# An experts layer that visits all eight experts for every token, against one that gathers each expert's own tokens

**Profiler page.** One profiled execution on the slowest core, in us unless ns is written; L12 is line 12 of the kernel. 1 busy time (PEld: TensorE's weight loads), 2 busy tenths in 40 slices (PEclk: granted clock), 3 DMA queues, 4 the chain that ended last, 5 costly groups with the idle time before them and its releaser, 6 DMA issues. The chain is left out here.

```text
span 2418.4 us, 36154 instructions
## 1 busy us (share of the span) xinstructions
PE 2066.8 (85%) x11680; PEld 1359.0 (56%) x11704; DVE 1674.9 (69%) x4331; ACT 1129.9 (47%) x2486; POOL 721.9 (30%) x1100
## 2 busy tenths in 40 slices
PE   6698999988998897667775898799699979999998
PEld 3344788764555455432333455588334338777888
DVE  5666777696675575779998665557679856666655
ACT  2254455543665453445552344422367734444433
POOL 0332688852110531048885331110211010000010
PEclk8599999996897699879997798799689979999989
DMA  8321000004210420000003220000511110000000
GB/s 341 98 57 28 1 1 1 1 1 131 54 45 19 118 59 8 1 1 0 1 1 97 76 49 14 1 1 1 175 37 44 35 44 1 1 1 1 1 1 18
DMA packets 60122, 94.59 MB, mean 39 GB/s; under 512 B 11361, under 2 KB 33185, under 8 KB 58785
## 3 DMA queue, kind: packets, MB, share of 16 engines
q1 hardware_dynamic: 29360, 55.29, 6.8%
q0 software_dynamic: 29952, 36.45, 6.2%
q10 hardware_dynamic: 624, 0.54, 0.1%
HBM read 65.50 MB, written 31.29 MB: 40 GB/s over the span
## 5 line engine op out<-in xcount | busy, mean ns | idle before, releaser
L1008 DVE TENSOR_REDUCE m<-banks 128x1 f32<-128x512 f32 (+3 forms) x512 | 272.4, 583 | 95.2 <-PE banks L1172 54.4
L1140 ACT ACTIVATE p<-banks 128x512 f32<-128x512 f32 (+3 forms) x512 | 234.3, 523 | 103.2 <-PE banks L1218 58.6
L1448 DVE TENSOR_REDUCE m<-banks 128x2 f32<-128x308 f32 x384 | 166.5, 475 | 128.9 <-PE banks L1772 74.0
L1170 PE MATMUL banks<-K,Qf 32*128 32x512 f32 (+2 forms) x512 | 182.4, 515 | 14.9 <-PEq L332 10.1
L2648 POOL TENSOR_TENSOR h_lo<-eh,h_hi 128x512 fp32r<-128x512 f32 x128 | 164.9, 1298 | 65.4 <-ACT h_hi L2713 62.2
L1216 PE MATMUL banks<-Q,K 32*128 32x512 f32 (+2 forms) x512 | 154.5, 504 | 15.0 <-ACT p L1140 13.1
L3332 PE MATMUL banks<-hc,w_start 128*128 128x512 f32 x256 | 126.1, 615 | 45.9 <-POOL hc L3268 45.9
L1716 ACT ACTIVATE p<-banks 128x512 f32<-128x512 f32 x240 | 132.5, 599 | 61.1 <-PE banks L1823 36.9
L2932 PEld LDWEIGHTS banks<-w_ffn,eh 128*128 128x128 f32 x1120 | 150.3, 196 | 15.5 <-DVE eh L2858 3.7
L3268 POOL TENSOR_TENSOR hc<-sh,cb 128x1024 f32<-128x1024 f32 x64 | 153.1, 2392 | 18.3 <-ACT cb L3291 9.1
L2932 PE MATMUL banks<-w_ffn,eh 128*128 128x128 f32 x1120 | 151.1, 280 | 3.4 <-DVE eh L2858 3.4
(11 more groups left out here) (446 smaller groups left out, 5068.2 us busy)
## 6 DMA issues: line engine op xcount, KB each, us to landing
Qf<-stack_q_plain POOLq DMA_DIRECT2D x48, 256.0 KB, 3.0
Qf<-stack_q_masked POOLq DMA_DIRECT2D x32, 256.0 KB, 3.0
K<-stack_k_self POOLq DMA_DIRECT2D x32, 256.0 KB, 3.1
w_ffn<-ffn_dram SPq DMA_DIRECT2D x1, 6144.0 KB, 35.2
stack_q_plain<-q_hi SPq DMA_DIRECT2D x24, 256.0 KB, 3.0
stack_q_masked<-q_hi SPq DMA_DIRECT2D x16, 256.0 KB, 2.9
stack_k_self<-k_hi SPq DMA_DIRECT2D x16, 256.0 KB, 3.7
K<-stack_k_ctx POOLq DMA_DIRECT2D x48, 80.0 KB, 2.7
```

The source lines that it names most:

```text
L1008: ins = dve.reduce_max(k.m[:, t, h:h + 1], bank[:, 0:(t + 1) * P if k.kind == "page" else S], AX)
L1140: nc.scalar.activation(k.p[:, x % PBUFS, q0:S], score_banks[x % 3][:, q0:S], ACT.Exp).then_inc(sem("exp_done"), 1)
L1170: last = pe.matmul(bank[:, 0:width], k.Qf[rows, n % k.nq, t * P:(t + 1) * P], k.K[rows, n % k.nks, 0:width], start=True, stop=True)
L1448: dve.reduce_max(k.m[:, t:t + 2, h], first_banks[c % 3][:].rearrange("p (a k) -> p a k", a=2)[:, :, 0:S2], AX).then_inc(sem("max_done"), 1)
```

**Timings so far.**

| what | value |
|---|---|
| median of three runs | 2414.49 us |
| span of the profiled execution | 2418.4 us |
| TensorE busy, over the whole span | 2066.8 us (85%) |
| VectorE, ScalarE, GpSimd busy, over the whole span | 1674.9, 1129.9, 721.9 us |
| VectorE, one product on 128x512 (lines 2684, 2685) | 684, 691 ns |
| ScalarE, one tanh on 128x512 (line 2728) | 600 ns |
| GpSimd, one low part on 128x512 (line 2648) | 1298 ns |

**Reference program.**

```python
def _L0_ffn_ref(x, router_w, gate_w, up_w, down_w):
    ...
    logits = xf @ router_w.T
    probs = jax.nn.softmax(logits, axis=-1)
    topk_p, topk_i = jax.lax.top_k(probs, TOP_K)
    topk_p = topk_p / topk_p.sum(axis=-1, keepdims=True)

    def body(out, inputs):
        e, gw, uw, dw = inputs
        sel = topk_i == e
        mask = sel.any(axis=-1)
        w_tok = (topk_p * sel).sum(axis=-1)
        cnt = mask.sum().astype(xf.dtype)
        mean_w = jnp.where(cnt > 0, w_tok.sum() / jnp.maximum(cnt, 1.0), 0.0)
        h = jax.nn.silu(xf @ gw.T) * (xf @ uw.T)
        eo = h @ dw.T
        out = out + mask[:, None].astype(xf.dtype) * eo * mean_w
        return (out, None)
...
    x = x + _L0_ffn_ref(_layernorm(x, axis=-1), L0_ffn_router_w, L0_ffn_gate_w, L0_ffn_up_w, L0_ffn_down_w)
```

**Patch.** The routing stays, and then each token's two picks get a place in a list that is sorted by expert and padded to whole tiles of 128 rows, at most 39 tiles. The normalized rows are stored in HBM; GpSimd gathers each tile's 128 rows by index, TensorE transposes them and multiplies by the weights of the one expert of the tile, at a column offset held in a register and in plain float32. Each tile's result is stored in HBM, and after the last one 32 gathers fetch the results back, two for each tile of tokens, which VectorE scales and adds to `x`. Router and experts become one block, semaphores are taken from a pool that is used again in each block, and the gate and up weights of this layer lie one after the other and no longer interleaved.

```diff
+PICKED = 2 * B * QT
+FULL_SLOTS, SLOTS, PACKED = (2 * B * S + E8 * (P - 1)) // P, 40, 8
+XGS, YS, HS, XTS = 4, 4, 2, 3
...
-    FFN0[f"w{_e}"] = (2 * 512, lambda i, e=_e: in_turn(i["L0_ffn_gate_w"][e].T, i["L0_ffn_up_w"][e].T))
+    FFN0[f"w{_e}"] = (2 * 512, lambda i, e=_e: side_by_side(i["L0_ffn_gate_w"][e].T, i["L0_ffn_up_w"][e].T))
...
+    "slot0": (SLOTS, lambda: np.broadcast_to(P * np.arange(SLOTS), (P, SLOTS))),
+    "octal": (SLOTS, lambda: np.broadcast_to(8.0 ** (np.arange(SLOTS) % PACKED), (P, SLOTS))),
+    "row": (1, lambda: np.arange(P)[:, None]),
+}
+SLOTB = {
...
+        self.rows = nc.dram_tensor("rows", (B * QT * P, P), F32, kind="Internal").ap()
+        self.results = nc.dram_tensor("results", (FULL_SLOTS * P, P), F32, kind="Internal").ap()
...
-    def vector(dve, ch):
+    def vector(dve, ch, slots):
...
+        slots()
...
-        ch.link(dve.tensor_tensor(flat(net.coef), k.pair[:, 1], over(k.one[:], 1, n), ALU.mult))
...
+def vector_slots(net, dve, ch, k, count_bank, rank_bank, index_bank):
+    w, sem, r = net.w, net.sem, k.router
+    picked = r.picks[:].rearrange("p i n e -> p e (i n)")
+    ch.link(dve.tensor_copy(k.taken[:], picked))
+    dve.tensor_tensor_scan(k.sums[:].rearrange("p e j -> p (e j)"), w("runs"), k.taken[:].rearrange("p e j -> p (e j)"), 0.0, ALU.mult, ALU.add).then_inc(sem("sums_ready"), 1)
+    dve.wait_ge(sem("counts_done"), 1)
+    ch.link(dve.tensor_scalar(k.padded_i[:], count_bank[:, 0:E8], float(P - 1), None, ALU.add))
+    ch.link(dve.tensor_scalar(k.padded_i[:], k.padded_i[:], -P, None, ALU.bitwise_and))
+    ch.link(dve.tensor_copy(k.padded[:], k.padded_i[:]))
+    ch.link(dve.tensor_tensor_scan(k.end[:], w("ones")[:, 0:E8], k.padded[:], 0.0, ALU.mult, ALU.add))
+    ch.link(dve.tensor_tensor(k.base[:], k.end[:], k.padded[:], ALU.subtract))
+    dve.wait_ge(sem("ranks_done"), 1)
+    ranks = rank_bank[:, 0:E8 * PICKED].rearrange("p (e j) -> p e j", e=E8)
+    ch.link(dve.tensor_tensor(k.at[:], ranks, over(k.base[:], 2, PICKED), ALU.add))
+    ch.link(dve.tensor_tensor(k.at[:], k.at[:], picked, ALU.mult))
+    ch.link(dve.reduce_sum(k.pos[:], k.at[:].rearrange("p e j -> p j e"), AX))
+    ch.link(dve.tensor_copy(k.pos_i[:], k.pos[:]))
+    dve.tensor_scalar(k.parts_i[:, 0], k.pos_i[:], P - 1, None, ALU.bitwise_and)
+    ch.link(dve.tensor_scalar(k.parts_i[:, 1], k.pos_i[:], 7, None, ALU.logical_shift_right))
+    ch.link(dve.tensor_copy(k.parts[:], k.parts_i[:]))
+    ch.link(dve.tensor_tensor(k.slot[:, :, 0], over(w("lanes")[:, 0:SLOTS], 1, PICKED), over(k.parts[:, 1], 2, SLOTS), ALU.is_equal))
+    for i in range(2):
+        own = slice(B * QT * i, B * QT * (i + 1))
+        last = dve.tensor_tensor(k.slot[:, own, 1], k.slot[:, own, 0], w("first_row").rearrange("p (n s) -> p n s", s=SLOTS), ALU.mult)
+    ch.link(last)
+    dve.tensor_scalar(k.slot[:, :, 0], k.slot[:, :, 0], w("row"), None, ALU.mult).then_inc(sem("slots_ready"), 1)
+    for j in range(PICKED):
+        last = dve.tensor_scalar(k.lane[:, j], w("lanes"), k.parts[:, 0, j:j + 1], None, ALU.is_equal)
+        if j % 4 == 3:
+            last.then_inc(sem("lanes_ready"), 1)
+    ch.link(dve.tensor_tensor(k.over[0:1], over(w("slot0")[0:1], 2, E8), over(k.end[0:1], 1, SLOTS), ALU.is_ge))
+    ch.link(dve.reduce_sum(k.expert[0:1], k.over[0:1], AX))
+    ch.link(dve.scalar_tensor_tensor(k.expert[0:1], k.expert[0:1], float(E8 - 1), w("octal")[0:1], ALU.min, ALU.mult))
+    ch.link(dve.reduce_sum(k.wordsf[0:1], k.expert[0:1].rearrange("p (g k) -> p g k", k=PACKED), AX))
+    dve.tensor_copy(k.words[0:1], k.wordsf[0:1]).then_inc(sem("words_ready"), 1)
+    dve.wait_ge(sem("index_done"), 1)
+    ch.link(dve.reduce_sum(k.rows[:], index_bank[:, 0:2 * SLOTS].rearrange("p (a s) -> p s a", a=2), AX))
+    dve.tensor_copy(k.index[:], k.rows[:]).then_inc(sem("index_ready"), 1)
+def tensor_slots(net, pe, k, count_bank, rank_bank, index_bank):
+    w, sem = net.w, net.sem
+    pe.wait_ge(sem("sums_ready"), 1)
+    pe.matmul(count_bank[:, 0:E8], w("onesb"), k.sums[:, :, PICKED - 1], start=True, stop=True).then_inc(sem("counts_done"), 1)
+    pe.matmul(rank_bank[:, 0:E8 * PICKED], w("onesb"), k.sums[:].rearrange("p e j -> p (e j)"), start=True, stop=False)
+    pe.matmul(rank_bank[:, 0:E8 * PICKED], w("below"), k.taken[:].rearrange("p e j -> p (e j)"), start=False, stop=True).then_inc(sem("ranks_done"), 1)
+    pe.wait_ge(sem("slots_ready"), 1)
+    for j in range(PICKED):
+        if j % 4 == 0:
+            pe.wait_ge(sem("lanes_ready"), j // 4 + 1)
+        last = pe.matmul(index_bank[:, 0:2 * SLOTS], k.lane[:, j], k.slot[:, j].rearrange("p a s -> p (a s)"), start=j == 0, stop=j == PICKED - 1)
+    last.then_inc(sem("index_done"), 1)
+def sparse_block(net, k, weight, table, hidden, ahead, constants):
...
+    x_banks = ps[4:8]
+    gate_banks, up_banks, hT_banks, xT_bank, y_bank = ps[0:2], ps[2:4], ps[4:6], ps[6], ps[7]
...
+    with nc.Block() as block:
+        @block.sync
+        def _(sp):
+            for t, src, loaded in constants:
+                sp.dma_start(t[:, :], src).then_inc(loaded, 16)
+            for b in range(B):
+                if b >= early:
+                    sp.wait_ge(sem("xn_ready"), b - early + 1)
+                sp.dma_start(rows_at[b], n.xn[:, b * QT:(b + 1) * QT, :]).then_inc(net.rows_sem, 16)
+            for s in range(FULL_SLOTS):
+                sp.wait_ge(sem("y_taken"), s + 1)
+                sp.dma_start(net.results[s * P:(s + 1) * P, :], k.y[:, s % YS, :]).then_inc(net.result_sem[s % YS], 16)
+        @block.gpsimd
+        def _(pool):
+            pool.wait_ge(net.rows_sem, stored)
+            pool.wait_ge(sem("index_ready"), 1)
+            for s in range(FULL_SLOTS):
+                if s >= XGS:
+                    pool.wait_ge(sem("xT_done"), B + s - XGS + 1)
+                pool.indirect_dma_start(k.xg[:, s % XGS, :], None, net.rows, bass.IndirectOffsetOnAxis(k.index[:, s:s + 1], 0)).then_inc(net.gathered_sem[s % XGS], 16)
+            for s in range(FULL_SLOTS - YS, FULL_SLOTS):
+                pool.wait_ge(net.result_sem[s % YS], kept(s))
+            for b in range(B):
+                for t in range(QT):
+                    for i in range(2):
+                        j = B * QT * i + B * t + b
+                        pool.indirect_dma_start(k.back[:, b, t, i, :], None, net.results, bass.IndirectOffsetOnAxis(k.pos_i[:, j:j + 1], 0)).then_inc(net.back_sem[b], 16)
+        @block.vector
+        def _(dve):
+            ch = Chain(dve, sem("dve_chain"))
+            def hidden_part(s):
+                g, u = gate_banks[s % 2], up_banks[s % 2]
+                dve.wait_ge(sem("act_done"), s + 1)
+                ch.link(dve.scalar_tensor_tensor(k.a[:, s % 2], k.t[:, s % 2], 1.0, g[:], ALU.add, ALU.mult))
+                dve.wait_ge(sem("up_done"), s + 1)
+                if s >= HS:
+                    dve.wait_ge(sem("h_turned"), s - HS + 1)
+                dve.scalar_tensor_tensor(k.h[:, s % HS], u[:], 0.5, k.a[:, s % 2], ALU.mult, ALU.mult).then_inc(sem("h_ready"), 1)
+            def take_result(s):
+                dve.wait_ge(sem("y_done"), s + 1)
+                if s >= YS:
+                    dve.wait_ge(net.result_sem[s % YS], kept(s - YS))
+                dve.tensor_copy(k.y[:, s % YS, :], y_bank[:, 0:P]).then_inc(sem("y_taken"), 1)
...
+            def add_back(b):
+                x = x_of(net, b)
+                dve.wait_ge(net.back_sem[b], net.back[b] + 16 * 2 * QT)
+                for i in range(2):
+                    for t in range(QT):
+                        last = dve.scalar_tensor_tensor(x[:, t, :], k.back[:, b, t, i, :], k.scale[:, i, B * t + b:B * t + b + 1], x[:, t, :], ALU.mult, ALU.add)
+                    ch.link(last)
+            vector_layernorm(dve, ch, net.x, n.xn, n, sem("xn_ready"), early)
+            for b in range(B):
+                dve.wait_ge(sem("logits_done"), b + 1)
+                ch.link(dve.tensor_copy(net.logits[:, :, b, :], ps[b][:, 0:QT * E8].rearrange("p (t e) -> p t e", t=QT)))
+            for _, _, loaded in constants:
+                dve.wait_ge(loaded, 16)
+            vector_route(dve, ch, lambda: vector_slots(net, dve, ch, k, ps[6], ps[4], ps[5]))
+            scales()
+            for s in range(FULL_SLOTS):
+                hidden_part(s)
+                if s >= 2:
+                    take_result(s - 2)
+            for s in range(FULL_SLOTS - 2, FULL_SLOTS):
+                take_result(s)
+            for b in range(B):
+                add_back(b)
+                if b < ahead:
+                    for i in range(PIECES):
+                        vector_norm_piece(dve, ch, net.x, n, b * QT, (b + 1) * QT, i)
+        @block.scalar
+        def _(act):
+            def take_rows(s):
+                act.wait_ge(sem("xT_done"), B + s + 1)
+                if s >= XTS:
+                    act.wait_ge(sem("up_done"), s - XTS + 1)
```

(212 more changed lines are left out.)

**Forecast.** TensorE was taken to set the stage's pace, before and in the slots. 271 + 8 + 164 + 53 = 496 us, 48 us earlier than 544.3, and some 4 us more, gave 2362 us, range 2315 to 2420 us.

**After the run.** The changed kernel took 2314.64 us, the median of four runs (2303.44 to 2318.19), against 2414.27 us, the median of four runs of the kernel before.

A forecast was written before the change was run, and what follows sets the result against it.

The forecast's parts named there:

- 39 slots: Experts' stage: one gathered tile each (gate, up, way down, transposes), replacing the steps; 164 us in all.
- 128 steps: Experts' stage of the kernel before: nine matmuls each, TensorE setting the pace, busy 233 of 240 us; all removed.
- serial sort: Before the first gather: sorting the picks as a chain on VectorE, about 18 us behind 6 us of routing.
- serial tail of gathers: After the last slot: 32 gathers back on GpSimd, 1.4 us each, 45 us, plus 8 us for last store, landing, addition.
- first gather issued at: End of routing and sorting, which start at 246.8 us: the first gather is issued near 271 us.
- filling the pipe: Start of the slots: the first gather, transpose and tanh take some 8 us.
- price of a slot: TensorE's products, way down and transposes for one tile, with waits and register arithmetic: 4.2 us.
- The feared case: Gather holds GpSimd through landing, 3.5 us; tail 120 us, kernel near 2435 us; slower by over 0.5%: 0.08.
- Making one block of router and experts: Joint of router and experts: with x_lo no longer formed, some 4 us more gain.

**Why the prediction was right in its direction and too small.**

The gain was forecast at 52 us and came out at 99.6 us; the time of 2314.64 us lies 0.4 us below the forecast range of 2315 to 2420 us. The mechanism was named: 39 slots that TensorE paces take the place of 128 steps that TensorE paced, less a serial sort ahead of them and a serial tail of gathers behind them. **The main cause is that TensorE computes 39 slots in 3.16 us each, back to back, where it had 128 steps before**; a step took 2.3 us (297.5 us from the routing to the next stage, over 128). Per row and expert a slot is dearer, 24.7 against 18.2 ns (3.16 us over 128 rows; 297.5 us over 16,384 rows). Its plain products cost 2.61 us for 128 rows, where the nine cut matmuls of 0.23 us, done for a quarter of the hidden size and 512 rows, came to some 2.0 us per 128 rows, and 0.55 us of transposes come on top. But 4,992 rows are computed in place of 16,384. That TensorE paces the slots was shown by doing the gate product, 0.86 us, twice in every slot: the stage grew by 33.5 us, the whole of 39 times 0.86 us.

The forecast sum, term by term (us; the first and the last row are moments from the start of the execution):

| term | predicted | measured |
|---|---|---|
| first gather issued at | 271 | 267.4 |
| filling the pipe, and draining it as measured | 8 | 9.5 |
| 39 slots | 164 | 123.2 |
| tail: last store, gathers back, additions | 53 | 48.7 |
| next stage starts at | 496 | 448.9 |

**The step that failed is the price of a slot: 4.2 us was taken, 3.16 us was measured.** It accounts for 41 of the 47 us by which the sum is off. The 4.2 us was made in two ways too large.

1. It added lengths of rows. The profile models the end of a matmul, and a row of back-to-back matmuls is longer than the time to the next one's start. The trace of the kernel before shows it too: a row of eight passes at 2404.37 us is 1.05 us long, and the next row starts at 2405.17 us. The gate and up products were taken at 2.0 us and cost 1.72 us (two times 0.86), the eight passes down 1.05 and 0.89, the four transposes 0.66 and 0.44, the transpose of the rows 0.2 and 0.11. Three quarters of a us came from there.
2. It added 0.3 us for waits and register arithmetic. The five distances from start to start make up the 3.16 us, and TensorE was busy for 110.00 of 110 us in the slots, so the trace shows no time for either.

The Trainium skill (Perfetto Trace Analysis, Identifying the Most-Contended Engine) says that the matmul busy share is no good measure of how close TensorE is to its roofline, the most that it could compute. This case's traces agree: TensorE was busy for 198.2 of 200 us in the steps before and for 110.00 of 110 us in the slots, and yet a product of 128x128 by 512 columns took 0.68 us in the steps (three cut matmuls from start to start) and 0.86 us in the slots.

That TensorE set the pace before was only half of the matter. With two of the nine matmuls of each step left out of the kernel before, which are 58 us of TensorE's time (0.23 us each, in 128 steps), and GpSimd's, ScalarE's and VectorE's work kept, the stage lost 22.1 us. VectorE then waited for ScalarE and GpSimd, and TensorE for GpSimd's low parts. This did no harm to the forecast, as the change takes the low parts and the other engines' share of the 128 steps away with the matmuls.

The tail was right in kind and nearly in size. The 32 gathers were taken at 1.4 us each, one behind the other, and cost 1.25 us. No row had timed such an issue, so that the 1.4 us came near is in part luck. With half of the gathers left out, the part behind the last slot fell from 49.0 to 29.5 us. The feared case, that a gather holds GpSimd until its rows have landed and the kernel ends slower at 2435 us, did not come: an issue takes 0.94 us though its landing takes 2.4 us, and the next issue follows after 0.30 us.

The serial sort was sized well: 15.8 us from the first of its rows to the first gather, forecast at 18 us. Filling and draining the pipe took 9.5 us for 8, and by an estimate some 2.7 us of that go with the clock, for which the forecast had no term: TensorE had little work while the picks were sorted, the granted clock stood at 0.50, and the first three products of the slots took 1.86, 1.71 and 1.71 us in place of 0.86 us each. Making one block of router and experts gave 2.3 us, where some 4 us were allowed: from the stage's first row to the first of the routing it is 10.1 us, and was 12.5 us before.

The reuse of semaphores from one pool, which is part of the change, was put at nothing in the sum. With it alone the kernel before took 8.7 us less (2405.99 against 2414.65 us): its clears of semaphores at the ends of blocks fell from 11.9 to 3.1 us in sum, and the time between blocks fell with them. In the changed kernel they also take 3.1 us. This term is larger than the 0.4 us by which the range was missed, but far smaller than the 47.6 us by which the gain was. Between the two profiled executions all that lies outside the experts' stage makes 5.1 us.

**What to carry to other kernels.**

Where the rows of a busy TensorE run back to back, price its work by the distance from start to start and not by the lengths of the rows. Sorting tokens by expert pays when the rows fall by more than the dearer form of the matmuls costs, here 3.3 times fewer rows at 1.36 times the price, even with a serial sort of 16 us and a serial tail of 49 us; those two are what is left to hide. Count what a change brings along besides: the shorter clears of semaphores here gave 8.7 us that have nothing to do with the experts. Before an engine's work is thinned, look for the second limit: a busy share of 99% says who is first, not how far behind the next one is.

**What the runs showed that was not expected.**

- An indirect gather of 128 rows of 512 bytes takes 0.94 us of GpSimd and 1.25 us from issue to issue, hardly varying (0.94 to 1.09 us), and lands after 2.4 to 2.5 us at the median. The Trainium skill (Perfetto Trace Analysis, DMA Instruction — SWDGE (GPSIMD)) says that the profiled end of such an instruction is the end of the descriptors' generation and not of the data's movement; the two numbers agree with that.
- A clear of a range of semaphores on VectorE costs time, and it lies on the path. In the kernel before, which gives each block new names and clears all that were given so far, the 23 clears grew from 0.13 us at the first block to 0.76 us at the last, 11.9 us in sum. With one pool for all blocks 23 clears took 3.1 us, and the time between blocks shrank by as much.
- The attention of the last layer, about 1,216 matmuls and the same work in every kernel, took 229 us at a granted clock of 0.87 before and 221 us at 0.91 with the pool of semaphores. No run here shows what moved the clock.
